# Column upsampling as two 64-row tiles of 138 columns, images in pairs

## The chip, the cores and the metric

The kernel runs on one core of a Trainium2 chip. The metric is the device time of one execution in microseconds (us). Five engines work side by side: TensorE (PE, with its weight loads shown as PEld), VectorE (DVE), ScalarE (ACT), GpSimd (POOL) and the queue of SyncE (SP). They wait for one another through semaphores.

## The reference, cut to what matters

The input is x, 8 batches of 128 channels of 128 x 128 pixels, in float32. Two layers follow each other; the change lies in the first.

```python
x = x + filtered_lrelu(gn(x), f)     # layer 0
x = x + spectral_conv(gn(x), ...)    # layer 1: rfft2, contraction of low modes, irfft2

def filtered_lrelu(x, f):            # f has 12 taps
    y = conv(x, 2 * f, along H, up=2)     # rows 128 -> 266
    y = conv(y, 2 * f, along W, up=2)     # columns 128 -> 266
    y = where(y >= 0, y, 0.01 * y)
    y = conv(y, f, along H, down=2)       # 266 -> 128
    return conv(y, f, along W, down=2)    # 266 -> 128
```

Each of the four filters is a multiplication by a banded matrix. The upsampling matrix is 128 x 266; its row i is nonzero in columns 2i to 2i + 11 alone. So its first 64 rows reach columns 0 to 137, and its last 64 rows reach columns 128 to 265.

## The kernel before, in words

Three stages run one after the other: phase1 (layer 0 and the forward transform of layer 1), phase2 (the contraction) and phase3 (the inverse transform and the last sum). The change is in phase1.

phase1 walks over 256 quads of four images each (4 channels of one batch), one quad per **step**. Loops hold eight steps in their body, with k = 4 to 11; at the end of the body the loop goes back. After each batch of 32 quads a block of spectra (`spectra`, L456) stands between two steps.

In a step, quad q is upsampled while quad q - 1 is downsampled. Matrix products are in split float16: a value is a high and a low half, and a product is three matmuls (high x high, high x low, low x high; `pairs`, L318). PSUM is a ring of four pairs of banks (`ring`, 2 x 512 float32 per pair); `pair_of(k, u)` gives the pair for the u-th use in a step, so that consecutive uses take the pairs in turn. PE's order within a step is written out (L385): 

- `up_cols` for images 0 and 1 (L401, L405): each image gives two output tiles t of 128 rows x 266 columns, in the two banks of one pair. Each tile is three matmuls with 128 rows of contraction (A as weights) that stream all 266 columns of the matrix `uth`. Six matmuls per image, one increment of `p_s2` at the end.
- `down_rows` (L414) of the quad before: 48 matmuls on Y and six on Yt, into one pair. It waits until DVE has taken A's low half of images 2 and 3 from this pair (`e_al`, L407), and for each image until POOL has made Y's low half (`e_yl`).
- `tails` (small leftovers Yb, Yc, At), then `up_rows` of the next quad's first two images (L430, from POOL's g).
- `up_cols` for images 2 and 3 (L433, L436). The pair of image 2 is free when DVE has made Yf of image 1 (`e_yf`); the pair of image 3 is the one that `down_rows` has written, and is free when DVE has made Z's low half from it (`e_zl`, L435).
- `up_rows` of the next quad's other images (L443), `down_cols` on Z, and `row_transform` for the spectra.

ACT reads a pair of `up_cols` as `L = 0.01 * y` (`sloped`, L534), DVE makes `Yf = max(y, L)` (L704), and ACT (odd images) or POOL (even images, L276) makes Y's high half in float16. POOL makes the low halves of all four (L283), one for Yt (L289), and g, the normalized quad after next (L249). In every fourth step (k % 4 = 2) POOL makes the variance for the next four quads as well (L255), before it goes on to images 2 and 3. ACT and DVE make Z's high and low halves from `down_rows` (L555, L718), and A's from `up_rows` (L528, L684).

phase2 has matmuls of another form that matter for comparison: `build` (L1128) contracts over 64 rows, in turn on rows 0 to 63 and 64 to 127, with 128 columns, and the two halves write different banks. They are followed by matmuls over all 128 rows (L1141).

Of the kernel before, what the change touches and what calls it, by code (L numbers as in the profile page):

```python
# [24 lines left out]
B, C, H, W = 8, 128, 128, 128  # L25
TAPS = 12
UPS = 2 * H + TAPS - 2
TAIL = UPS - 2 * 128
IMGS = 4
QUADS = C // IMGS  # L30
NQ = B * QUADS
LO = 64
HI0 = (128 - TAPS + 2) // 2
TL0 = (256 - TAPS + 2) // 2
TLN = H - TL0
TR = IMGS * TAIL
MODES = 64
# [4 lines left out]
UNITS6 = 16  # L42
# [10 lines left out]
def wait(eng, sem, n):  # L53

    if isinstance(n, int) and n <= 0:
        return
    eng.wait_ge(sem, n)  # L57
# [22 lines left out]
def phase1(nc, x, ut_d, dt_d, dtail_d, mask_d, dfth_d, dftw_d, ones_d, x1, spec):  # L80
    with ExitStack() as ctx:
# [3 lines left out]
        def sem(name):  # L85
            return ctx.enter_context(nc.semaphore(name))

        ring = ctx.enter_context(nc.psum_tensor("ring1", [128, 4, 2, 512], F32))
# [11 lines left out]
        uth = sb("uth", [128, 2, UPS], F16)  # L100
        dth = sb("dth", [128, 2, LO + H - HI0], F16)
        dtailh = sb("dtailh", [TR, 2, IMGS * TLN + TLN], F16)
        A = sb("A", [128, 2, 2, IMGS, UPS], F16)
# [37 lines left out]
        g_ok = sem("g_ok")  # L141
        p_s1, p_s2, p_s3, p_tl, p_s4, p_s5, p_s6 = [sem(n) for n in ("p_s1", "p_s2", "p_s3", "p_tl", "p_s4", "p_s5", "p_s6")]
        p_st, p_st2 = sem("p_st"), sem("p_st2")
        e_ah, e_al, e_at = sem("e_ah"), sem("e_al"), sem("e_at")
        e_l, e_lt = sem("e_l"), sem("e_lt")
        e_yf, e_yha, e_yhp, e_yl = sem("e_yf"), sem("e_yha"), sem("e_yhp"), sem("e_yl")
        e_ytf, e_yth, e_ytl, e_yb, e_yc = [sem(n) for n in ("e_ytf", "e_yth", "e_ytl", "e_yb", "e_yc")]
        e_zh, e_zl, e_zth, e_ztl = sem("e_zh"), sem("e_zl"), sem("e_zth"), sem("e_ztl")
        e_x1, e_g, e_p6, e_s6 = sem("e_x1"), sem("e_g"), sem("e_p6"), sem("e_s6")
# [10 lines left out]
        def pair_of(k, u):  # L160
            return (9 * k + u) % 4
# [155 lines left out]
        def _(pe):  # L317
            def pairs(out, data, const, start=False, stop=False):  # L318
                for n, (v, c) in enumerate(((0, 0), (0, 1), (1, 0))):
                    mm = pe.matmul(out, data(v), const(c), start=(start and n == 0), stop=(stop and n == 2),  # L320
                                   skip_group_check=True)
                return mm
# [3 lines left out]
                    mm = pe.matmul(ring[:, pr, m, 0:UPS], g[:, k % 2, 2 * n + m, :], ut[:], start=True, stop=True)  # L326
                mm.then_inc(p_s1, 1)

            def up_cols(k, m, pr):
                for t in range(2):  # L330
                    mm = pairs(ring[:, pr, t, 0:UPS], lambda v: A[:, k % 2, v, m, 128 * t:128 * t + 128],
                               lambda v: uth[:, v, :], start=True, stop=True)
                mm.then_inc(p_s2, 1)

            def x_sums(h, pair):

# [48 lines left out]
            def step(q, k, up=True, nxt=True, down=True, rows=True, next_half=None, batch=None, after=None):  # L385
                e, o = k % 2, 1 - k % 2
                pr = [pair_of(k, u) for u in range(9)]
# [7 lines left out]

                if up:
                    pe.wait_ge(e_al, 2 * q + 1)
                    wait(pe, e_yf, 4 * q - 1)
                    if after is not None:
                        pe.wait_ge(e_s6, UNITS6 * after + 13)  # L400
                    up_cols(k, 0, pr[0])  # L401
                    wait(pe, e_yf, 4 * q)
                    if after is not None:
                        pe.wait_ge(e_s6, UNITS6 * after + 14)
                    up_cols(k, 1, pr[1])  # L405
                if up:
                    pe.wait_ge(e_al, 2 * q + 2)  # L407
                else:
# [21 lines left out]
                    up_rows(q + 1, k + 1, 0, pr[4])  # L430
                if up:
                    pe.wait_ge(e_yf, 4 * q + 2)
                    up_cols(k, 2, pr[5])  # L433
                    if down:
                        pe.wait_ge(e_zl, q)  # L435
                    up_cols(k, 3, pr[6])  # L436
                if nxt:
                    pe.wait_ge(e_ytf, q + 1)
                    if down:
# [76 lines left out]
        def _(act):  # L516
# [13 lines left out]
            def step(q, k, up=True, nxt=True, down=True, rows=True, j5=None, next_half=None, batch=None):  # L530
                e, o = k % 2, 1 - k % 2
                pr = [pair_of(k, u) for u in range(9)]

                def sloped(m, u):  # L534
                    act.wait_ge(p_s2, 4 * q + m + 1)
                    wait(act, e_yf, 4 * q + m - 1)
                    act.activation(L[:, m % 2], ring[:, pr[u], :, 0:UPS], ACT.Copy, scale=SLOPE).then_inc(e_l, 1)  # L537

# [951 lines left out]
```

## Time and profile before

| | us |
|---|---|
| median of 3 runs (5276.94 to 5283.75) | 5283.1 |
| span of the profiled execution, first to last instruction | 5274.8 |
| PE busy | 4858.2 (92%) |
| DVE busy | 4012.8 (76%) |
| ACT busy | 3413.0 (65%) |
| POOL busy | 2969.9 (56%) |

The page gives the profiled execution by its span; the time of that execution with what lies around it is not on it, and is taken to be that of the runs. phase1 takes the first 2800 us of the span, phase2 lies from there to about 4800, phase3 is the rest. In phase1 alone PE is busy for 2661.0 of 2800 us, POOL for 2303.2, DVE for 2209.4 and ACT for 1977.4. Busy time of PE is modelled: matmuls overlap, and the distance from one start to the next tells more than the length of one.

### The profile page before, as it was taken

The page shows a single profiled execution, that of the slowest core. Times are in us where ns is not written, and L with a number is a line of the kernel's source. Part 1 is how long each engine was busy: PE and PEld are TensorE (multiplying, and loading weights), DVE is VectorE, ACT ScalarE, POOL GpSimd, SP SyncE. Part 2 cuts the span into 40 slices and gives each one's busy share as a digit, 9 for nine tenths or more (in the row PEclk, how much of TensorE's full clock was granted, in tenths as well). Part 3 has the DMA queues.
Part 4 walks back from the last instruction along what each step waited for, and adds up shares of the span by engine and source line. Part 5 has one row for each costly group of instructions (what it writes and reads, how often), then busy time and mean ns, then how long its engine had stood idle before and what let it go on. Part 6 is the DMA issues. An engine that isn't in the chain of part 4 may idle for free. (4 is left out here: it accounts for less than half of the span.)

```text
span 5274.8 us, 209562 instructions
## 1 busy us (share of the span) xinstructions
PE 4858.2 (92%) x83744; PEld 4311.7 (82%) x83744; DVE 4012.8 (76%) x6181; ACT 3413.0 (65%) x6422; POOL 2969.9 (56%) x3014
## 2 busy tenths in 40 slices
PE   8999999999999999999996689889898998988999
PEld 6888888888888888888886688888888888888999
DVE  6787777877877778778786888888888888883333
ACT  6767767767677677676773566666666666663332
POOL 7968969969689699696991333333333333330000
PEclk9999999999999999999997899999999999999999
DMA  1131131131311311313114122222222222227999
GB/s 53 54 109 55 50 110 54 51 109 54 106 57 51 110 54 50 109 54 106 58 48 146 49 79 76 68 80 64 80 75 68 80 64 80 74 69 307 420 421 398
DMA packets 606585, 553.09 MB, mean 105 GB/s; under 512 B 14900, under 2 KB 540084, under 8 KB 589364
## 3 DMA queue, kind: packets, MB, share of 16 engines
q1 hardware_dynamic: 606132, 546.48, 31.4%
q8 instruction: 354, 5.80, 0.5%
q14 instruction: 99, 0.81, 0.0%
HBM read 277.99 MB, written 268.44 MB: 104 GB/s over the span
## 5 line engine op out<-in xcount | busy, mean ns | idle before, releaser
L1227 DVE TENSOR_TENSOR Ml<-ring,Mh 128x1024 f16<-128x1024 f32 x1024 | 1198.9, 1218 | 201.5 <-ACT Mh L1194 193.6
L283 POOL TENSOR_TENSOR Y<-Yf,Y 128x532 f16<-128x532 f32 x1024 | 1207.1, 1200 | 48.0 <-ACT Y L541 5.1
L1194 ACT ACTIVATE Mh<-ring 128x1024 f16<-128x1024 f32 x1024 | 986.6, 1022 | 301.6 <-PE ring L1128 301.0
L1128 PE MATMUL ring<-wcur,b_hi 64*128 64x128 f16 x16384 | 749.1, 217 | 175.9 <-DVE Ml L1227 136.6
L1128 PEld LDWEIGHTS ring<-wcur,b_hi 64*128 64x128 f16 x16384 | 610.0, 94 | 248.0 <-DVE Ml L1227 154.3
L320 PE MATMUL ring<-uth,A 128*128 128x266 f16 x6144 | 788.6, 277 | 1.0 <-DVE Yf L704 0.5
L704 DVE TENSOR_TENSOR Yf<-ring,L 128x532 f32<-128x532 f32 x1024 | 690.7, 709 | 118.6 <-ACT L L537 94.5
L1128 PE MATMUL ring<-wcur,b_lo 64*128 64x128 f16 x8192 | 715.8, 216 | 0.0
L320 PEld LDWEIGHTS ring<-uth,A 128*128 128x128 f16 x6144 | 599.3, 98 | 137.8 <-issue 3.2
L537 ACT ACTIVATE L<-ring 128x532 f32<-128x532 f32 x1024 | 600.6, 605 | 37.8 <-issue 15.9
L326 PE MATMUL ring<-ut,g 128*128 128x266 f32 x2048 | 576.2, 404 | 50.6 <-POOL g L249 50.6
L684 DVE TENSOR_TENSOR A<-ring,A 128x532 f16<-128x532 f32 x512 | 363.9, 711 | 247.1 <-ACT A L528 241.4
L249 POOL TENSOR_SCALAR g<-xb,rstd,nmr 128x512 f32<-128x512 f32 x256 | 537.6, 2100 | 18.8 <-POOL nmr L245 18.6
L1082 POOL COPY wcur<-w_hi 128x128 f16 (+1 forms) x128 | 37.6, 294 | 869.0 <-PE ring L1128 803.7
L276 POOL CAST Y<-Yf 128x532 f16<-128x532 f32 x512 | 321.2, 627 | 327.9 <-DVE Yf L704 325.4
L1153 PE MATMUL ring<-pout,am 128*128 128x256 f32 x2048 | 477.5, 386 | 8.6 <-DVE pout L1235 0.9
L1141 PE MATMUL ring<-xs,Mh 128*128 128x32 f16 x8192 | 446.0, 177 | 37.9 <-DVE pout L1235 32.8
L1141 PEld LDWEIGHTS ring<-xs,Mh 128*128 128x128 f16 x8192 | 420.4, 96 | 69.0 <-DVE pout L1235 43.8
L326 PEld LDWEIGHTS ring<-ut,g 128*128 128x128 f32 x2048 | 351.3, 191 | 152.2 <-issue 103.5
L541 ACT ACTIVATE Y<-Yf 128x532 f16<-128x532 f32 x512 | 329.0, 643 | 225.8 <-DVE Yf L704 225.0
L1143 PE MATMUL ring<-xs,Ml 128*128 128x16 f16 x8192 | 440.5, 169 | 0.0
L1153 PEld LDWEIGHTS ring<-pout,am 128*128 128x128 f32 x2048 | 380.0, 190 | 72.9 <-DVE pout L1235 19.4
(140 smaller groups left out, 9848.9 us busy)
## 6 DMA issues: line engine op xcount, KB each, us to landing
xb<-in_x SPq DMA_DIRECT2D x128, 512.0 KB, 4.3
x<-x1b SPq DMA_DIRECT2D x64, 1024.0 KB, 6.8
spec<-sp_out SPq DMA_DIRECT2D x256, 256.0 KB, 3.5
xin<-spec SPq DMA_DIRECT2D x128, 512.0 KB, 6.4
fd<-ft SPq DMA_DIRECT2D x128, 512.0 KB, 4.2
F<-fd SPq DMA_DIRECT2D x64, 1024.0 KB, 20.1
xq<-x SPq DMA_DIRECT2D x64, 1024.0 KB, 16.9
out<-yq SPq DMA_DIRECT2D x64, 1024.0 KB, 18.6
```

The costliest lines, as they stand in the source:

```text
L249: pool.tensor_scalar(g[:, k % 2].rearrange("p i w -> p (i w)"), xb[:, k % SLOTS].rearrange("p i w -> p (i w)"), rstd[:, k // HALF % 2, k % ...
L283: pool.tensor_tensor(Y[:, e, 1, m], Yf[:, m], Y[:, e, 0, m], ALU.subtract).then_inc(e_yl, 1)
L320: mm = pe.matmul(out, data(v), const(c), start=(start and n == 0), stop=(stop and n == 2), skip_group_check=True)
L326: mm = pe.matmul(ring[:, pr, m, 0:UPS], g[:, k % 2, 2 * n + m, :], ut[:], start=True, stop=True)
L537: act.activation(L[:, m % 2], ring[:, pr[u], :, 0:UPS], ACT.Copy, scale=SLOPE).then_inc(e_l, 1)
L704: dve.tensor_tensor(Yf[:, m], ring[:, pr[u], :, 0:UPS], L[:, m % 2], ALU.max).then_inc(e_yf, 1)
L1128: mm = pe.matmul(ring[:, UNIT_PAIR[n], t, 128 * k:128 * k + 128], b[r, z, 4 * u + k, :], wcur[r, z, w, :], start=(part == 0), stop=(part = ...
L1141: pe.matmul(o, Mh[:, z, y, :], xs[:, z, y].rearrange("p v r b -> p (v r b)"), start=True, stop=False)
L1143: mm = pe.matmul(o[:, 0:16], Ml[:, z, y, :], xs[:, z, y, 0].rearrange("p r b -> p (r b)"), start=False, stop=True)
L1153: mm = pe.matmul(ring[:, AUX, bank, 256 * z:256 * z + 256], am[:, z, r, C * u:C * u + C], pout[:, z, r, 4 * h:4 * h + 4, :].rearrange("p b ...
L1194: act.activation(hi, ps, ACT.Copy).then_inc(e_hi, 1)
L1227: dve.tensor_tensor(lo, ps, hi, ALU.subtract).then_inc(e_lo, 1)
```

## The change

`up_cols` now takes two images at once. Each matmul over 128 rows and 266 columns becomes two matmuls over 64 rows and 138 columns: rows 0 to 63 with columns 0 to 137, and rows 64 to 127 with columns 128 to 265. The two of a couple write different banks (tiles t) of the image's pair. After three couples the two halves swap banks, so that each bank gets both. In between stand the first three couples of the other image. Before an image's second half PE waits for both matmuls that ended its first half, by a new semaphore `p_half` on which each of the two counts. `p_s2` is now counted twice per image, and ACT's wait is written accordingly. PE waits for the pairs of both images before it starts the first of the two: for `e_yf` of the step before (images 0 and 1), and for `e_yf` and `e_zl` (images 2 and 3).

```diff
-            def up_cols(k, m, pr):
-                for t in range(2):
-                    mm = pairs(ring[:, pr, t, 0:UPS], lambda v: A[:, k % 2, v, m, 128 * t:128 * t + 128],
-                               lambda v: uth[:, v, :], start=True, stop=True)
-                mm.then_inc(p_s2, 1)
+            def up_cols(q, k, first, prs):
+                for swap in range(2):
+                    for n, pr in enumerate(prs):
+                        if swap == 1:
+                            pe.wait_ge(p_half, 8 * q + 2 * (first + n) + 2)
+                        for part, (v, c) in enumerate(((0, 0), (0, 1), (1, 0))):
+                            for half in range(2):
+                                t = half ^ swap
+                                rows, cols = slice(64 * half, 64 * half + 64), slice(128 * half, 128 * half + UPT)
+                                mm = pe.matmul(ring[:, pr, t, cols],
+                                               A[rows, k % 2, v, first + n, 128 * t:128 * t + 128], uth[rows, c, cols],
+                                               start=(swap == 0 and part == 0), stop=(swap == 1 and part == 2),
+                                               skip_group_check=True)
+                                if part == 2:
+                                    mm.then_inc(p_s2 if swap else p_half, 1)
...
                     pe.wait_ge(e_al, 2 * q + 1)
-                    wait(pe, e_yf, 4 * q - 1)
-                    if after is not None:
-                        pe.wait_ge(e_s6, UNITS6 * after + 13)
-                    up_cols(k, 0, pr[0])
                     wait(pe, e_yf, 4 * q)
                     if after is not None:
                         pe.wait_ge(e_s6, UNITS6 * after + 14)
-                    up_cols(k, 1, pr[1])
+                    up_cols(q, k, 0, (pr[0], pr[1]))
...
                     pe.wait_ge(e_yf, 4 * q + 2)
-                    up_cols(k, 2, pr[5])
                     if down:
                         pe.wait_ge(e_zl, q)
-                    up_cols(k, 3, pr[6])
+                    up_cols(q, k, 2, (pr[5], pr[6]))
...
-                    act.wait_ge(p_s2, 4 * q + m + 1)
+                    act.wait_ge(p_s2, 8 * q + 2 * m + 2)
```

UPT is 138.

## Rows read from the trace of the kernel before

**Rows 1.** The page, TensorE's granted clock in 40 slices (9 is full)
```profile
PEclk9999999999999999999997899999999999999999
```
**Rows 2.** Windows, busy us (x instructions) of PE, PEld, DVE, ACT, POOL; clock; DMA
```profile
1200.00:1500.00 300.00, 286.77 (x3827) 247.58 (x3825) 237.75 (x408) 209.89 (x459) 239.43 (x262) 0.99 0.27 77
```
**Rows 3.** Lines by form, 300 to 1500 us: busy, mean ns, idle before
```profile
L320 PE MATMUL ring<-uth,A 128*128 128x266 f16 x2567 | 331.4, 278 | 0.0
```
**Rows 4.** Timeline of PE, step k = 8: start, length, line, tiles, count
```profile
1043.16 1.63 PE L320 MATMUL ring<-dth,Y 128*128 128x64 f16 x48
1044.73 0.31 PE L320 MATMUL ring<-dtailh,Yt 40*128 40x20 f16 x6
1045.18 0.34 PE L320 MATMUL ring<-dth,Yb 128*40 128x64 f16 x6
...
1046.06 1.16 PE L326 MATMUL ring<-ut,g 128*128 128x266 f32 x4
1047.06 1.53 PE L320 MATMUL ring<-uth,A 128*128 128x266 f16 x12
1048.43 1.06 PE L326 MATMUL ring<-ut,g 128*128 128x266 f32 x4
```
**Rows 5.** The same view, the start of the next step's down_rows
```profile
1052.68 1.63 PE L320 MATMUL ring<-dth,Y 128*128 128x64 f16 x48
```
**Rows 6.** Timeline of DVE, step k = 8
```profile
1044.70 0.22 DVE L691 TENSOR_TENSOR Yc<-Yt,mask 40x80 f16<-40x80 f16 x1
...
1046.13 1.23 DVE L718 TENSOR_TENSOR Z<-ring,Z 128x1024 f16<-128x1024 f32 x1 [0.60 <-ACT Z L555]
...
1048.87 1.33 DVE L704 TENSOR_TENSOR Yf<-ring,L 128x532 f32<-128x532 f32 x2 [0.25 <-ACT L L537]
...
1051.42 0.71 DVE L684 TENSOR_TENSOR A<-ring,A 128x532 f16<-128x532 f32 x1
```
**Rows 7.** Timeline of ACT, step k = 8
```profile
1045.07 1.02 ACT L555 ACTIVATE Z<-ring 128x1024 f16<-128x1024 f32 x1 [0.72 <-PE ring L320]
...
1048.25 1.09 ACT L537 ACTIVATE L<-ring 128x532 f32<-128x532 f32 x2
```
**Rows 8.** Timeline of POOL, g of steps k = 5 to 9; idle before
```profile
1023.11 2.08 POOL L249 TENSOR_SCALAR g<-xb,rstd,nmr 128x512 f32<-128x512 f32 x1
...
1028.44 0.69 POOL L289 TENSOR_TENSOR Yt<-Ytf,Yt 40x266 f16<-40x266 f32 x1 [0.23 <-ACT Yt L570]
...
1034.27 2.15 POOL L249 TENSOR_SCALAR g<-xb,rstd,nmr 128x512 f32<-128x512 f32 x1 [0.30 <-POOL nmr L245]
...
1043.13 2.08 POOL L249 TENSOR_SCALAR g<-xb,rstd,nmr 128x512 f32<-128x512 f32 x1
...
1052.80 2.08 POOL L249 TENSOR_SCALAR g<-xb,rstd,nmr 128x512 f32<-128x512 f32 x1
```
**Rows 9.** Timeline of POOL, g of steps k = 11 and 4, the loop's return between
```profile
1003.50 2.09 POOL L249 TENSOR_SCALAR g<-xb,rstd,nmr 128x512 f32<-128x512 f32 x1
...
1013.87 2.08 POOL L249 TENSOR_SCALAR g<-xb,rstd,nmr 128x512 f32<-128x512 f32 x1
```
**Rows 10.** Timeline of PE just after the loop's return (k = 4)
```profile
1004.98 0.79 PE L320 MATMUL ring<-dth,Y 128*128 128x69 f16 x20 [0.43 <-issue]
```
**Rows 11.** Timeline of phase2, 64-row couples on PE, and who feeds and follows them
```profile
3498.93 1.23 DVE L1227 TENSOR_TENSOR Ml<-ring,Mh 128x1024 f16<-128x1024 f32 x1 [0.23 <-ACT Mh L1194]
...
3500.21 0.29 PE L1128 MATMUL ring<-wcur,b_hi 64*128 64x128 f16 x4 [1.57 <-DVE Ml L1227]
...
3500.84 0.22 PE L1128 MATMUL ring<-wcur,b_lo 64*128 64x128 f16 x2
...
3501.12 1.02 ACT L1194 ACTIVATE Mh<-ring 128x1024 f16<-128x1024 f32 x1 [1.31 <-PE ring L1128]
...
3502.18 0.22 PE L1128 MATMUL ring<-wcur,b_lo 64*128 64x128 f16 x2
3502.33 0.19 PE L1141 MATMUL ring<-xs,Mh 128*128 128x32 f16 x1
```

More of the change, by code:

```diff
@@ L29 @@
 IMGS = 4
+UPT = H + TAPS - 2
 QUADS = C // IMGS
@@ L143, in phase1 @@
         p_st, p_st2 = sem("p_st"), sem("p_st2")
+        p_half = sem("p_half")
         e_ah, e_al, e_at = sem("e_ah"), sem("e_al"), sem("e_at")
```

## The prediction

> **What bounds the kernel now.** I read the page first: TensorE's clock stands at its upper level, 2.4 GHz, in nearly every slice of phase1 [rows 1], so its matmuls can be priced at one speed. Then the windows: in 300 us of phase1 PE is busy for 287, while POOL and DVE have 239 and 238 and ACT 210 [rows 2]. PE looks like the bound, with POOL next. The groups by line say the same of the matmuls that change: no idle time before 2567 of them [rows 3]. The timelines show how firm that is. In an ordinary step PE goes from one down_rows to the next in 1052.68 - 1043.16 = 9.52 us [rows 4, 5], its pieces joined end to end but for 0.14 us before Yb. POOL's g comes 8.86 us after the one before where POOL alone sets the pace (1034.27 to 1043.13), and 9.67 us where it waits for PE (1043.13 to 1052.80) [rows 8]. The step with the variance is POOL's: 1023.11 to 1034.27, 11.16 us, with two short waits in it. So of four steps one is POOL's, one goes at POOL's 8.86, and two go at PE's pace. Only those two, and what becomes of them, can give time back: the room is under 1 us per step, however fast the new matmuls are.
>
> **The new block on PE.** Now 12 matmuls of 266 columns take 1048.43 - 1047.06 = 1.37 us, 114 ns each [rows 4]. They become 24 matmuls with 24 weight loads, in 12 couples. The nearest row is phase2's build: from 3500.84 to 3502.18 lie 24 couples of 64 rows and 128 columns, 55.8 ns per couple [rows 11], so both halves run side by side, weight loads included. Between 128 and 266 columns a couple or matmul grows by 58 ns, so 138 columns cost about 60 ns.
>
> - Twelve couples: 0.72 us.
> - Changing between 64 and 128 rows: after build's last couple the next matmul starts 3502.33 - 3502.18 = 0.15 us later instead of 0.056, so 0.095 more [rows 11]. Twice per block: 0.19.
> - The wait between the halves. The first image's last couple starts at 0.12 and ends 0.22 later (the length of a matmul of 128 columns there), at 0.34. After the two counts of a couple ACT starts 3501.12 - 3501.06 = 0.06 us after the end; PE behind DVE's Ml starts 3500.21 - 3500.16 = 0.05 after it [rows 11]. PE behind itself isn't in the trace: from below 0.06; from above the 0.26 between Yc's end at 1044.92 and PE's 1045.18, where several waits follow each other [rows 4, 6]. I take 0.09, since here one wait stands ahead of one matmul. So the second half starts at 0.43 instead of 0.36, a stall of 0.07. The other image's first half is ready at 0.30 + 0.22 + 0.09 = 0.61, just when its turn comes: no stall. Behind this wait stand the rest of the block and all of PE's later work; ACT's L of both images waits for them.
>
> The block is 0.72 + 0.19 + 0.07 = 0.98 us instead of 1.37. Two per step would take 0.78 from PE's 9.52.
>
> **What takes some of it back.** Images 2 and 3 now wait together for Z's low half, which only image 3 needed. In the trace Z's low half ends at 1046.13 + 1.23 = 1047.36, and image 2 starts at 1047.06 [rows 4, 6]: PE will stand there for 0.35 us, with up_rows, down_cols, the row transform and the next quad's first block queued behind. That makes a loop through four engines. Counted from the end of Z's low half:
>
> - PE starts the block at 0.05; image 2's last couple starts at 0.05 + 0.43 + 0.12 = 0.60 and ends at 0.82; ACT can read it at 0.88. ACT itself is ready at 0.89: from its Z (1045.07) to L (1048.25) it needs 3.18 us, and Z's low half ends 2.29 after the first of these [rows 6, 7].
> - DVE's Yf of image 2 follows 0.62 later (1048.87), at 1.51. A's low half of images 2 and 3 starts 2.55 after that (1051.42) and takes 0.71 [rows 6]: 4.77. down_rows may start at 4.82.
> - PE itself: block over at 0.05 + 0.79 + 0.095 = 0.94; up_rows to the next quad's block 2.88 (1052.68 - 1.37 - 1048.43); that block 0.98: 4.80. So both arrive together, at 4.82.
> - down_rows to Yt 1.57, to ACT's Z 0.34, to DVE's Z 1.06, its length 1.23 [rows 4, 6, 7]: 9.02.
>
> The ordinary step becomes 9.02 us instead of 9.52. POOL stays under it with 8.86. Next to be late is g: its end comes 1052.80 + 2.08 - 1048.87 = 6.01 after Yf [rows 6, 8], so at 7.52; up_rows wants it at 4.82 + 1046.06 - 1043.16 = 7.72 [rows 4].
>
> Costed at nothing: waiting for both Yf of the step before (they end at 1.51 + 1.33 = 2.84, the block starts at 3.82); the counts on p_s2 (image 0 comes to ACT 0.05 later, image 1 earlier); the wait for the later spectrum unit, seven times in the run, which image 1 had already, with down_rows waiting for the one after it (without that cover half a block each, 3 us in all).
>
> **The sum.** Steps come in groups of four, of two kinds that alternate; 256 steps give 31 of each between the ends. In the kind of [rows 8] the two PE steps go from 9.67 and 9.52 to 9.02: 1.15. In the variance step PE's tails come earlier, and POOL's wait of 0.23 before Yt goes: 1.38 together. In the other kind the body returns to its start: g to g takes 1013.87 - 1003.50 = 10.37 [rows 9], 0.85 over an ordinary step, and PE shows 0.43 us idle for which nothing but the issue is named [rows 10]. PE had worked off what it held. The new block has 48 more instructions to fetch and works faster, so the stall grows: by nothing at best, by what two blocks save (0.78) at worst. I take the middle, 10.3: 0.07 saved there, 0.22 in the next step (9.24 from 1013.87 to 1023.11 [rows 8, 9]), 0.23 in the variance step: 0.52. All together 31 x (1.38 + 0.52) = 59 us. The profiled span of 5274.8 becomes 5216; the runs' median is 8.3 above that span, so 5224.
>
> **Rivals.**
>
> *POOL's floor.* If PE and the loop fall under 8.86 in every step, also where the body returns, a group takes 10.93 + 3 x 8.86 = 37.5 us, 1.8 and 2.1 less than now: 31 x 3.9 = 121, so 5162. For it: POOL's steps already run without a gap. Against: the loop's 9.02 has four engines' full durations in it.
>
> *Most of it is eaten.* If the loop is 0.3 to 0.5 longer than counted, an ordinary step stays at 9.3 to 9.5. At 9.35 the first kind saves 0.72, the other nothing: 31 x 0.6 = 20, so 5264 or closer to now. For it: two images are held for one bank pair; every link was priced from another place.
>
> *PE is slow to pass a wait: slower.* Three links of the loop are waits of PE (Z, swap, A). If each takes the 0.26 us seen at Yb instead of 0.05 to 0.09, the step is 9.02 + 0.21 + 0.17 + 0.21 = 9.61. It decides from about 0.17 extra per wait, where the step is back at 9.52. At 9.61 the first kind still gains about 0.2 by the variance step; in the other the stall at the return stands on top (9.61 + 0.85 + 0.78 = 11.2 for 10.37, 0.4 in the next step): 1.0 lost. 31 x 0.8 = 25 more: 5308. Against: one wait ahead of one matmul took 0.05.
>
> *The halves don't run side by side: slower.* Then 24 matmuls of 60 ns and the switches are 1.63 us, PE needs 0.05 + 1.54 + 2.88 + 1.63 = 6.10 to down_rows and the step 10.3: 31 x (1.4 + 1.9) = 102, so 5385. Against: phase2's couples at 55.8 ns. The Trainium skill speaks for it in "TensorE: Matmul & The Clock Gate", section "Back-to-back issue gap": a sustained stream of weight load and matmul at 128 columns is given 81 ns per matmul. By that, an estimate, 24 matmuls would be 1.94 us without the switches and the change would lose. The trace has 28 ns per matmul of this very form, and I go by it.
>
> **Chances.** Forecast (5195 to 5260) 0.58; POOL's floor 0.12; most of it eaten 0.14; slow waits 0.10; not side by side 0.06. Runs tell about 0.2% apart, here 10.6 us. Faster by more: the first two and a third of the third, 0.75. Within: 0.11. Slower: 0.14. The range of 8 in 10 goes from the floor to the middle of the third and fourth, 5160 to 5295.
>
> **What would show it.** After the change: couples on `uth,A` 60 ns apart; a block of 0.98 us; one gap of 0.07 in it; an idle PE before the second block, ended by DVE's Z (L718); 9.0 us from down_rows to down_rows; POOL's wait before Yt gone in the variance step; a longer issue gap after the return. The forecast is wrong if the gap between the halves is over 0.2 us, if couples stand 100 ns or more apart, or if the ordinary step stays at 9.5 with PE idle for longer than the blocks save.

## The result: slower by half a per cent, and the profile after

The changed kernel takes 5313.56 us in the median (5308.43 to 5323.89, 5 runs) beside 5283.10 (5276.94 to 5287.39): ratio 1.0057, 95% interval 1.0043 to 1.007. Forecast were 5224 us and a range that ended at 5295. The profiled span grew from 5274.8 to 5307.4, and all of that lies in phase1: DVE's last Z of it comes at 2829.9 us instead of 2797.3.

From the page of the changed kernel, its engines and two of its groups (busy, mean ns | idle before, what ended it):

```profile
span 5307.4 us, 223586 instructions
PE 4757.2 (90%) x89888; PEld 4110.2 (77%) x89888; DVE 4019.1 (76%) x6181; ACT 3406.9 (64%) x6422; POOL 2960.0 (56%) x3014
L342 PE MATMUL ring<-uth,A 64*128 64x138 f16 x12288 | 512.3, 225 | 39.3 <-issue 27.4
L328 PE MATMUL ring<-ut,g 128*128 128x266 f32 x2048 | 625.4, 430 | 60.8 <-POOL g L251 60.8
```

PE is busy for 101 us less, and yet the end comes later: 27.4 of the 39.3 us of idle time ahead of the new matmuls are put down to "issue", that is, PE waited for nothing the profile shows. Phase1 as one window, before and then after (PE, PEld, DVE, ACT, POOL; granted clock; DMA):

```profile
0.00:2797.00 2797.00, 2659.80 (x36081) 2288.35 (x36081) 2207.88 (x3790) 1976.98 (x4342) 2303.22 (x2500) 1.00 0.25 71
```
```profile
0.00:2830.00 2830.00, 2558.81 (x42225) 2085.82 (x42225) 2213.14 (x3791) 1971.71 (x4343) 2293.22 (x2500) 0.98 0.25 70
```

The mean clock fell as well. Of stretches at its lower level (1.2 of 2.4 GHz) the trace of before has 23.9 us in phase1, that of after 139.9.

To see which steps lost, take the interval from DVE's Z in one step to its Z in the next, for each place in the loop body (medians, and the sum over the whole run of after minus before):

| interval, step k to k+1 | before us | after us | sum over the run us |
|---|---|---|---|
| 8 to 9 | 9.52 | 9.34 | -6.7 |
| 9 to 10 | 9.52 | 9.34 | +1.5 |
| 10 to 11 | 9.86 | 9.98 | +2.4 |
| 11 to 4, the body's return | 10.88 | 12.32 | **+37.8** |
| 4 to 5 | 9.32 | 9.44 | +6.7 |
| 5 to 6 | 9.52 | 9.25 | -7.6 |
| 6 to 7 | 9.86 | 9.98 | +3.3 |
| 7 to 8, the variance | 10.31 | 9.81 | -4.9 |

The return is where the time went. PE's timeline over one of the inner loop's returns after the change (start, length, line, tiles, count, idle before):

```profile
849.58 1.16 PE L406 MATMUL ring<-dfth,x1b 128*128 128x128 f32 x8
852.51 0.97 PE L342 MATMUL ring<-uth,A 64*128 64x138 f16 x24 [1.78 <-issue]
853.42 0.97 PE L322 MATMUL ring<-dth,Y 128*128 128x64 f16 x26
855.00 0.85 PE L322 MATMUL ring<-dth,Y 128*128 128x64 f16 x22 [0.61 <-issue]
```

No semaphore ends either gap. The view of the loop's own line has the reason among PE's sequencer rows: durations of the branch that closes the inner loop, ns, as least / median / most. Of 21 executions 14 jump back; the seven that fall through are the short ones. Before, then after:

```profile
L174 PEldq COMPARE_BRANCH  x21: 80/353/402, 138.7 to 2407.6; - x21
```
```profile
L176 PEldq COMPARE_BRANCH  x21: 87/3002/3337, 137.1 to 2430.8; - x21
```

The jump back took 0.35 us and now takes 3.0. The outer loop's six jumps stayed at 0.35 to 0.38 us, one of them at 1.03; the rest loop's two went from 367 and 460 ns to 2563 and 2903.
### The profile page after: what moved, and what is told of

Read it like the earlier page. It is cut to its first block and busy times, and to the rows that moved or that the text cites. A ratio compares the mean times of both kernels' runs of the same rounds, so it can differ in the third digit from the quotient of the medians.

```text
span 5307.4 us, 223586 instructions
## 1 busy us (share of the span) xinstructions
PE 4757.2 (90%) x89888; PEld 4110.2 (77%) x89888; DVE 4019.1 (76%) x6181; ACT 3406.9 (64%) x6422; POOL 2960.0 (56%) x3014
## 5 line engine op out<-in xcount | busy, mean ns | idle before, releaser
L328 PE MATMUL ring<-ut,g 128*128 128x266 f32 x2048 | 625.4, 430 | 60.8 <-POOL g L251 60.8
L342 PE MATMUL ring<-uth,A 64*128 64x138 f16 x12288 | 512.3, 225 | 39.3 <-issue 27.4
L251 POOL TENSOR_SCALAR g<-xb,rstd,nmr 128x512 f32<-128x512 f32 x256 | 533.4, 2084 | 18.8 <-POOL nmr L247 18.6
L342 PEld LDWEIGHTS ring<-uth,A 64*128 64x128 f16 x12288 | 370.6, 95 | 219.0 <-issue 141.4
L328 PEld LDWEIGHTS ring<-ut,g 128*128 128x128 f32 x2048 | 362.9, 197 | 192.5 <-issue 118.3
L322 PE MATMUL ring<-dth,Y 128*128 128x64 f16 (+1 forms) x12288 | 444.4, 196 | 62.0 <-POOL Y L285 33.9
L322 PEld LDWEIGHTS ring<-dth,Y 128*128 128x128 f16 x12288 | 402.1, 98 | 105.6 <-POOL Y L285 41.8
```

Of the source, the lines that this page charges most:

```text
L251: pool.tensor_scalar(g[:, k % 2].rearrange("p i w -> p (i w)"), xb[:, k % SLOTS].rearrange("p i w -> p (i w)"), rstd[:, k // HALF % 2, k % ...
L342: mm = pe.matmul(ring[:, pr, t, cols], A[rows, k % 2, v, first + n, 128 * t:128 * t + 128], uth[rows, c, cols], start=(swap == 0 and part ...
```

## The experiments

Theories, as the expectations name them: **A**, the longer body (some 2690 of PE's instructions for 2265, a weight load counted as two, for itself and its matmul) is too long for its hint; **B**, code arrives when it arrives, and PE just gets there sooner; **C**, the loss lies in the blocks, in the common wait for Z; **D**, the hint stands too early; **E**, the code's place decides. "Inner" and "rest" are the two loops over the body, "outer" the one around them.

**The price of a jump that is not served.** The kernel before, without hints on the inner loops:

```
-  return nc.Fori(0, end, engines=ON_PE, hint_back_edge=True)
+  return nc.Fori(0, end, engines=ON_PE)
```

> The kernel before, matmuls untouched, with the hint for the inner loops' return taken out. Theory A: the 16 taken branches go from 0.35 to about 3 us without any change of the matmuls; 16 times 2 to 3 us give 5310 to 5335. Theory B: a slower PE hides the fetch, the time rises by under 10 us. Theory C says nothing of it.

5335.26 beside 5285.51, ratio 1.0095 (1.0079 to 1.0111).

```profile
L174 PEldq COMPARE_BRANCH  x21: 79/3355/3886, 139.0 to 2460.0; - x21
```

16 jumps of 3.3 to 3.9 us cost 49.8 us, 3.1 each: all that each takes beyond 0.35 us is lost. By this price the changed kernel's 16 slow jumps are worth more than its whole loss.

**A later hint (A, D).** The inner loops' hint at the head of the fifth step, in the changed kernel and in the one before; then at the head of the eighth step:

```
   for k in range(8):
       q = 8 * t + 4 + k
+      if k == 4 and mark is not None:          # 7 in the third kernel
+          mark.append(pe.mark_branch_hint_location())
```

> The changed kernel, with one edit: PE's hint for the loop's return stands at the head of the fifth of the eight steps instead of at the head of the body. Theory A (the hint at the body's head no longer serves a body of some 2660 PE instructions, so the branch back waits 2.6 to 3.3 us for code, 16 times, and the clock is halved after it): the taken branch goes back to about 0.35 us, the step over the return from 13.5 to about 11, and the time falls by 40 to 50 us to 5262 to 5274. Theory B (the code arrives when it arrives, and PE, being faster, only gets to the return earlier): the branch stays near 3 us and the time at 5305 to 5320. Theory C (the loss lies in the blocks themselves, at the wait for both banks): as B, with the branch cured and the time still above 5300.

> The kernel before with the hint moved to the fifth step, as the control for the first run. Theory A: the branch takes 0.35 us there already, so nothing changes: 5278 to 5288. If the place of the hint has a worth of its own, it shows here: under 5272.

> The changed kernel with the hint at the head of the eighth step, some 330 PE instructions and 9 us ahead of the branch back. Theory D (a hint brings the loop's head only when PE's instruction store doesn't hold it any more; at the fifth step it still does, and loses it before the branch): the branch takes 0.35 us, the step over the return falls from 12 to 14 us to 10 or 11, the time by 35 to 50 us to 5263 to 5280. Theory E (the position of the body in the code decides, by what was shifted): the branch stays near 3 us, 5305 to 5325. Theory B (the code arrives when it arrives): as E.

5318.93, ratio 1.0057 (1.0041 to 1.0073); 5280.62, 0.9991 (0.9981 to 1.0001); 5313.08, 1.0057 (1.0045 to 1.007). In the changed kernel the inner and the rest loops' jumps keep 2.4 to 3.3 us wherever the hint stands, in the other 0.35 to 0.40 (one of 16 has 0.66). D falls, and a hint that is merely forgotten over a long body does too.

**Half of the change.** Images 0 and 1 alone by the new block (a body of 2458), then images 2 and 3 alone (2466). The edit of the first, where up_one holds the six matmuls of 266 columns that one image had before:

```
+                    up_one(k, 2, pr[5])
                     if down:
                         pe.wait_ge(e_zl, q)
-                    up_cols(q, k, 2, (pr[5], pr[6]))
+                    up_one(k, 3, pr[6])
```

> The change for images 0 and 1 alone; images 2 and 3 as before, so no common wait for Yf and Z, and a body of about 2460 PE instructions, between the two. Theory A: if the size up to which the hint serves lies above that, the branch takes 0.35 us and the time is 5262 to 5280; if below, near 3 us and 5300 to 5320. Theory C: the ordinary step falls to 9.1 to 9.2 us since the wait for Z is gone, against 9.25 to 9.34 with the whole change; without C it stays at 9.25 or more.

> The change for images 2 and 3 alone (with the common wait for Yf and Z), images 0 and 1 as before; a body of about 2460 PE instructions. The return: 0.35 us, as in the run with images 0 and 1 alone, if the size of the body decides. The ordinary step: with the common wait costing PE more than the block saves (0.35 us of standing for 0.39 saved) 9.4 to 9.55; the time 5270 to 5290.

5292.97, ratio 1.0008 (0.9997 to 1.0019); 5298.18, 1.0039 (1.0026 to 1.0052). The first kernel's inner loop, and then its rest loop, which holds the same body:

```profile
L176 PEldq COMPARE_BRANCH  x21: 87/357/396, 138.2 to 2419.0; - x21
...
L181 PEldq COMPARE_BRANCH  x3: 88/2182/2247, 2612.9 to 2775.0; - x3
```

The second kernel shows the same split: 342 to 405 ns in the inner loop, 2472 and 2642 in the rest loop. One body, one hint, two answers in one run: its length alone can't be what decides, nor how fast PE gets there. What differs is where the copy lies. The ordinary step is 9.60 us in the first of the two kernels and 9.59 in the second, longer than before (9.52): C's 9.1 to 9.2 for the first, which has no common wait for Z, did not come, nor did the 9.4 to 9.55 for the second. The Trainium skill, "Runtime: NRT & Kernel Launch", section "Instruction fetch mechanics", says that code is fetched in blocks of 256 instructions, in sequence, and that a taken branch with its target outside of the blocks at hand must wait for a fetch; of hints it says nothing. The traces agree on that wait: every jump of 2 us or more had a packet of code on its way (below). I took its 256 as a trial period. Counted up to the branch, the remainder by 256 is 80 (inner), 69 (outer), 31 (rest) before: served. In the half kernels it is 115 and 126 (inner) and 43 and 62 (outer), mostly served, and 198 and 227 (rest), not. After the change: 91 (outer) served, 189 and 221 not. This is theory E.

**The loops' heads moved to the start of a block** (E):

```
+  head_slot={mybir.EngineType.PE: 0}
```

> The changed kernel with the heads of PE's inner loops laid on the start of a block of 256 instructions; the hint stays at the head of the body. Theory E: the branch takes 0.35 us, 5263 to 5280. Theory D: the body is as long as before, so the branch stays near 3 us and the time at 5305 to 5325.

5309.12, ratio 1.005 (1.0037 to 1.0063). Inner jumps take 1.1 to 2.0 us instead of 3.0, the outer loop's 2.6 to 2.8 instead of 0.37, and a new jump into each loop 2.9 or more (0.4 at the first of the eight). Place moves the price about, but this mends nothing.

**The common wait for Z (C).** The eighth-step kernel with the wait for Z put between the first halves of images 2 and 3:

```
+                        if swap == 0 and n == 1 and between is not None:
+                            pe.wait_ge(*between)
```

> As the first run, and the wait for Z's low half stands between the first halves of images 2 and 3 instead of ahead of both. If the common wait for both pairs is a link of the ordinary step's loop (theory C), the step falls from 9.25 to 9.34 by 0.1 to 0.2 us and the time by another 10 to 25 us under the first run; if the loop runs by ACT and A's low halves, as the trace of the changed kernel suggests (L of image 2 starts right behind ACT's Yt), by under 5 us.

5339.94, ratio 1.0115 (1.01 to 1.0129). The ordinary step stays at 9.34 and 9.25. C falls. What is worse in its trace lies elsewhere: inner and rest jumps of 2.8 to 3.8 us, and 215 us of phase1 at the lower clock (157 without the finer wait).

**Moving the code, first try.** Register instructions at the start of PE's program:

```
+                for _ in range(n): nc.regs_alu(pad, pad, 1, op=ALU.add)
                 pe.wait_ge(c_ld, 16 * len(ld_consts))
```

> 192 register instructions that do nothing stand at the very start of TensorE's program, where it waits for its constants anyway; every later instruction of the changed kernel is the same, 192 places further on. Places are TensorE's recorded instructions (a weight load counted as two) up to a branch, divided by 256, the remainder. The changed kernel's inner return stands at 189 and moves to about 125, its outer one from 91 to 27, the rest loop's from 221 to 157. Theory E (the place of the code decides whether a hinted return is served; 31 to 126 were, 187 to 227 weren't): inner returns 0.35 us (2.6 to 3.3 before the shift), the outer and the rest loop's open; the 14 inner returns give back some 2.5 to 3 us each, 35 to 42 us: 5268 to 5282 in all, a little faster than the kernel before (5283). Theory A (the body is too long for its hint): branches stay at 2.6 to 3.3 us, 5309 to 5320. Theory B (code arrives when it arrives): the same as A.

> As the run with 192 idle instructions, with 96: the changed kernel's inner return moves from 189 to about 29, the rest loop's from 221 to 61, the outer one from 91 to 187. Theory E: rest loop's two returns 0.35 to 0.45 us, the inner ones 0.35 too if 29 is still among the served places, the seven outer ones, served before the shift, now 2 to 3.3 us. In all 35 to 45 us less from inner and rest, 15 to 21 us more from the outer: 5285 to 5300. Theories A and B: no branch changes its time, 5309 to 5320.

> As the run with 192 idle instructions, with 168: the inner return moves to about 101, the rest loop's to 133, the outer one to 3. Theory E: inner returns 0.35 us; if the served places reach from 31 to somewhere between 126 and 187, the rest loop's too; the outer one at the start of a block is open. 5265 to 5285. Theories A and B: 5309 to 5320.

> The kernel before with 109 idle instructions at the start of TensorE's program: no matmul, wait or order is changed. Its inner return moves from 80 to about 189 (where the changed kernel has it), the outer one from 69 to 178, the rest loop's from 31 to 140. Theory E: the 14 inner returns rise from 0.35 to some 3 us, the seven outer ones too if 178 is not served; 14 to 21 times 2.5 to 3 us, so 35 to 60 us more than the kernel before: 5318 to 5343. Theories A and B: no change, 5276 to 5290.

5324.03, 5322.13, 5326.31 and 5279.88; ratios 1.0071 (1.0057 to 1.0084), 1.0076 (1.0062 to 1.009), 1.0082 (1.0068 to 1.0096) and 0.9999 (0.999 to 1.0008). No branch changed, which would be E's end, but the traces count 223586 and 209562 instructions, as without the additions: they aren't in the program, and nothing was moved. The four are repeats, and tell nothing of E.

**Moving it with instructions that stay.** Small matmuls near the start, where PE waits for GpSimd's first g:

```
                 x_sums(0, 0)
+                for _ in range(96):             # 48; 54 in the kernel before
+                    pe.matmul(ring[:, 3, 0, 0:16], uth[:, 0, 0:128], uth[:, 0, 0:16], start=True, stop=True)
                 pe.wait_ge(g_ok, 1)
```

> 96 small matmuls (16 columns, into bank columns that nothing reads) stand near the start of TensorE's program, behind the first statistics, where it waits some 6 us anyway; with their weight loads they are 192 places, and every later instruction of the changed kernel is the same. Places are TensorE's recorded instructions (a weight load counted as two) up to a branch; the remainder by 256 is named. Inner return 189 to 125, outer 91 to 27, rest loop's 221 to 157. Theory E (the place decides: 31 to 126 were served, 187 to 227 weren't): the 14 inner returns 0.35 us in place of 2.6 to 3.3, 35 to 42 us back, 5268 to 5285. Theory A (the body is too long to be served): no branch changes, 5309 to 5325.

> The kernel before with 54 such small matmuls, 108 places: no other instruction is changed. Inner return 80 to 188 (where the changed kernel has it), outer 69 to 177, rest loop's 31 to 139. Theory E: 14 inner returns at some 3 us in place of 0.35, and the seven outer ones where 177 isn't served: 35 to 60 us more than the kernel before, 5318 to 5343. Theory A: no change, 5276 to 5290.

> The changed kernel with 48 such small matmuls, 96 places: inner return 189 to 29, rest loop's 221 to 61, outer 91 to 187. Theory E: the inner and the rest loop's returns 0.35 us, the seven outer ones, served so far, 2 to 3 us. Theory A: outer 0.35, the others 2.4 to 3.3 as they are.

5305.68, ratio 1.0039 (1.0026 to 1.0053); 5317.87, ratio 1.0065 (1.0048 to 1.0082); and 5272.2 in a single run. First the branches of the changed kernel moved by 192 (inner, rest), then those of the kernel before moved by 108 (inner, outer, rest):

```profile
L176 PEldq COMPARE_BRANCH  x21: 88/357/417, 138.8 to 2428.4; - x21
...
L181 PEldq COMPARE_BRANCH  x3: 88/362/367, 2626.2 to 2782.9; - x3
```
```profile
L174 PEldq COMPARE_BRANCH  x21: 80/2955/3329, 138.9 to 2449.3; - x21
...
L70 PEldq COMPARE_BRANCH  x7: 83/3222/3678, 413.5 to 2560.0; - x7
...
L179 PEldq COMPARE_BRANCH  x3: 80/360/372, 2638.5 to 2795.4; - x3
```

This is the pair that decides. With not one matmul of the loop touched, the changed body's jumps fall from 3.0 to 0.36 us, and the old body's rise from 0.35 to 3.0 and cost 35.5 us (5317.87 - 5282.41). A and B fall; E holds for these jumps. The kernel before had been lucky with its place; the change moved its code out of it.

One thing goes against E's forecast of 5268 to 5285 for the first. Its seven passes out of the inner loop, where the branch isn't taken, now look like this on PE:

```profile
297.03 0.86 PE L342 MATMUL ring<-uth,A 64*128 64x138 f16 x19
300.94 0.50 PE L342 MATMUL ring<-uth,A 64*128 64x138 f16 x5 [3.06 <-issue]
301.38 2.86 PE L322 MATMUL ring<-dth,Y 128*128 128x64 f16 x48
```

A stall of 3.06 us in the middle of a block, ended by nothing shown, and behind it down_rows takes 2.86 us instead of 1.64 (below): the window right after it has the granted clock at its lower level.

```profile
301.40:306.00 4.60, 4.60 (x68) 3.87 (x67) 1.86 (x4) 2.39 (x6) 1.09 (x1) 0.50 0.02 4
```

Neither kernel has a stall of that length there unmoved. The seven add up to 20.4 us (1.91 to 3.10 each), two more of 2.2 us stand behind the outer and the rest loop, and phase1 has 177 us at the lower clock. What the jumps gave back went there. The two half kernels lose time at the same passes: 11.3 to 14.5 us from Z to Z, where the kernel before has 10.3 to 10.9.

**All branches at places that were served.** 73 small matmuls at the start and 20 each in two steps of the part behind the inner loop; then 22 at the start and 25 each in the two steps of every body in which PE waits for g (fill counts those of a step):

```
+                for _ in range(fill):
+                    pe.matmul(ring[:, pr[3], 0, 480:496], uth[:, 0, 0:128], uth[:, 0, 0:16], start=True, stop=True)
                 if down:
                     pe.wait_ge(e_yb, 2 * q)
```

> The changed kernel with its branches moved to places that were served: 73 small matmuls near the start, and 20 each in two steps of the part behind the inner loop (seven times run, in stretches where TensorE waits 0.5 us or more before its tails). The inner return comes to 79 and the outer to 61, near where the kernel before has them (80, 69); the rest loop's to 191, not served, 2 x 2.5 us. Theory E with fall-through: as in the kernel before, where both stood near there, 0.35 us for all 21 and no stall of 2 to 3.3 us behind the loop's end. From the changed kernel moved by 96, whose single look gave 5272 with 38 us in 20 branches and 18 us of stalls without a wait: 31 and some 15 us less, 5 more for the rest loop: 5225 to 5250, faster than both kernels. Rival (the fetch of code is what is short, and what is taken from the branches comes back as stalls elsewhere): 5270 to 5310.

> As the placed kernel, with 22 small matmuls near the start and 25 each in the two steps of every body in which TensorE waits for GpSimd's g (1.2 us between two matmuls): inner return 77, outer 79, rest loop's 53. They fill 0.67 us of that idle time. Theory E: 0.35 us for all 23 returns; and if the idle time is what halves the clock in the step behind it (11.2 us in place of 9.8 in 8 to 20 of 32 steps), those steps stay at 9.8: 5215 to 5240, 5 to 15 us below the placed kernel. If the filling only pushes the tails and the clock stays as it is: as placed or up to 10 us above. Rival as for placed: 5270 to 5310.

5287.78, ratio 1.0008 (1.0 to 1.0017), and 5308.42, ratio 1.0047 (1.0034 to 1.006). Both miss. The placed kernel's inner, outer and rest branches, and one of its passes out of the inner loop:

```profile
L176 PEldq COMPARE_BRANCH  x21: 87/357/412, 136.9 to 2408.9; - x21
...
L71 PEldq COMPARE_BRANCH  x7: 83/458/1557, 404.4 to 2525.4; - x7
...
L181 PEldq COMPARE_BRANCH  x3: 88/2887/2907, 2608.4 to 2769.0; - x3
```
```profile
647.02 1.92 PE L322 MATMUL ring<-dth,Y 128*128 128x69 f16 x31 [2.96 <-issue]
```

The inner jumps came back as reckoned, and the rest loop's at 191 didn't, also as reckoned. But the outer loop's six took 0.36 to 1.56 at 61, and seven stalls put down to issue, 2.4 to 3.0 us each and 18.8 together, came up again, six behind the inner loop and one behind the outer, where the kernel before has none with its branches at nearly the same places (80, 69). In the second kernel jumps of all three loops took 0.36 to 1.77 us at places of 52 to 79, all within what had been served. So the branch's place alone is not the rule; something else comes in, and these runs don't show what. Nor did filling 0.67 us of PE's idle time keep the clock up: 160 us at the lower level, for 164 in the placed kernel.

**The lowest time again.**

> The changed kernel moved by 96 places once more, now timed in rounds: its one look gave 5272.2 us beside 5282.4 of the kernel before, with inner returns of 0.6 to 2.2 us, outer ones of 2.2 to 2.8 and the fewest stretches at half clock of the changed kernels. If that look is its level: 5265 to 5280, ratio 0.997 to 0.999, faster than both kernels. If the look was a lucky one, as the level of the placed kernel suggests (5272 to 5293 in 12 runs): 5280 to 5295, no difference from the kernel before.

5282.73, ratio 1.0 (0.999 to 1.001): the single run of 5272 was a low one. Inner jumps of 0.45 to 2.0 us, and outer ones, at 187, at 2.2 to 2.9:

```profile
L176 PEldq COMPARE_BRANCH  x21: 87/573/2017, 140.8 to 2414.7; - x21
...
L71 PEldq COMPARE_BRANCH  x7: 83/2663/2943, 410.6 to 2527.1; - x7
```

This is the best version of the change: 48 idle matmuls make it 31 us faster than as it was put, and level with the kernel before. None beats that one.

**What a slow jump waits for.** The page lists packets of 16 KB on a queue of the kind instruction, 354 before and 411 after. Between two inner jumps there are 10 of them before and 12 after, so the body is fetched anew in every pass. During the slow jump of the timeline above (window 849.2 to 852.1 of the kernel after) one of them moves; around the jump at 842.93 in the kernel before (840.5 to 843.6) none does. The DMA view, before and then after:

```profile
DMA packets 0, 0.00 MB, mean 0 GB/s; under 512 B 0, under 2 KB 0, under 8 KB 0
```
```profile
q8 instruction: 1, 0.02, 2.1%
```

The traces of all 20 kernels, before, after and the runs above, hold 448 taken jumps of these loops. In none of the 198 under 0.5 us was such a packet on its way; in each of the 187 of 2 us and more one was; and for each of the 63 between, one had started 0.4 to 2.2 us ahead of the jump. All these 250 jumps end 1.33 to 1.53 us after their packet has landed. The stalls behind a loop end 1.2 to 1.6 us after one, too, all nine in the kernel moved by 192 and all seven in the placed one. So a served jump is one whose code was fetched before it, and a slow one waits for its code. That the packet holds the jump's target is argued from its time; the trace doesn't give its address.

## Why the prediction was wrong, by its own steps

**The step that failed** is the one on the return: "so the stall grows: by nothing at best, by what two blocks save (0.78) at worst. I take the middle, 10.3". The intervals over an inner return are 13.4 to 13.7 us in the median, where 10.8 to 10.9 stood, and 16 jumps cost some 2.65 us more each. The 0.43 us of idle time in [rows 10] was read as a stall that scales with how fast PE works. What a jump costs hangs on whether its code has been fetched, and so on where the code lies, and that was no term of the sum. The row for it stood in the trace of before, 353 ns on the branch, and I hadn't opened it.

Neither [rows 9] nor [rows 10] shows a return. The branch there wasn't taken; PE ran straight on into the part behind the inner loop:

```profile
L174 PEldq COMPARE_BRANCH  x1: 80/80/80, 1000.8 to 1000.8; - x1
```

The 0.43 us end 1.4 us after an instruction packet that landed at 1003.55, so this was a wait for code as well. From Z to Z such a pass out of the inner loop takes 9.81 us in the median after the change, where 10.55 stood (10.91 at this one): what the forecast let grow became shorter, and the taken jumps, of which it had no row, cost the time.

**The new block** came out as priced. The couples' starts in the block at 906.26 are 0, 0.070, 0.132, 0.191, 0.250 and 0.312 us, then 0.445: couples 0.058 to 0.070 apart (0.060 forecast), and 0.133 to the second half, a stall of 0.075 (0.07 forecast). From the last couple at 0.757 to the next matmul at 0.91 lie 0.15, as in [rows 11]. The block takes 0.91 us (0.98 forecast, 1.37 before, [rows 4]); over all 512 blocks of phase1 the medians are 0.061 per couple, 0.133 and 0.91. So the halves do run side by side, 29 to 31 ns per matmul in most couples; the 81 ns of the Trainium skill's "TensorE: Matmul & The Clock Gate", section "Back-to-back issue gap", don't hold for matmuls that share the array in couples here, and that rival is out.

**The ordinary step** is 9.34 us or 9.25 where 9.02 were forecast. PE in one step after the change:

```profile
901.83 1.64 PE L322 MATMUL ring<-dth,Y 128*128 128x64 f16 x48
...
904.28 0.34 PE L322 MATMUL ring<-dth,Yb 128*40 128x64 f16 x6 [0.57 <-DVE Yc L700]
...
905.16 1.16 PE L328 MATMUL ring<-ut,g 128*128 128x266 f32 x4
906.26 0.98 PE L342 MATMUL ring<-uth,A 64*128 64x138 f16 x24
907.17 1.16 PE L328 MATMUL ring<-ut,g 128*128 128x266 f32 x4
...
911.17 1.03 PE L322 MATMUL ring<-dth,Y 128*128 128x64 f16 x28
```

DVE and then ACT in the same step:

```profile
902.51 1.37 DVE L713 TENSOR_TENSOR Yf<-ring,L 128x532 f32<-128x532 f32 x2
903.80 0.22 DVE L700 TENSOR_TENSOR Yc<-Yt,mask 40x80 f16<-40x80 f16 x1
...
904.81 1.23 DVE L727 TENSOR_TENSOR Z<-ring,Z 128x1024 f16<-128x1024 f32 x1 [0.18 <-ACT Z L564]
...
907.85 1.33 DVE L713 TENSOR_TENSOR Yf<-ring,L 128x532 f32<-128x532 f32 x2
...
910.40 0.71 DVE L693 TENSOR_TENSOR A<-ring,A 128x532 f16<-128x532 f32 x1
```
```profile
903.75 1.02 ACT L564 ACTIVATE Z<-ring 128x1024 f16<-128x1024 f32 x1 [0.29 <-PE ring L322]
...
906.37 0.61 ACT L537 ACTIVATE A<-ring 128x532 f16<-128x532 f32 x1 [0.55 <-PE ring L328]
906.88 0.41 ACT L579 ACTIVATE Yt<-Ytf 40x266 f16<-40x266 f32 x1
907.21 1.12 ACT L546 ACTIVATE L<-ring 128x532 f32<-128x532 f32 x2
```

Most links hold: down_rows to DVE's Z 2.98 us (2.97 forecast), L to Yf 0.64 (0.62), Yf to A 2.55 (2.55), A's end to down_rows 0.06 (0.05). The one that doesn't is ACT between its Z and its L: 3.46 us instead of 3.18. ACT's L of image 0 now starts only as its block ends (at 901.87 us), so Yf of images 0 and 1 starts 0.68 us after down_rows, where it started 0.24 after it in the step of [rows 4]; Yc stands behind it on DVE and comes 1.97 us after down_rows (1.54 before, [rows 4, 6]); PE waits 0.57 for it ahead of Yb, up_rows moves back with it, and ACT waits 0.55 for up_rows ahead of its A, with Yt and L queued behind. The 3.18 had been taken as if it were ACT's own work. This is 0.28 of the missing 0.32, a term that was mis-sized. The stand of 0.35 us at the wait for Z, which the forecast wanted to see, is gone with it, since PE comes later: it waits for Z ahead of the new block 11 times in all of phase1, 5.6 us together. It is the forecast's rival "most of it is eaten", at a step of 9.3.

**The variance step** did what was said: POOL's Yt has no wait ahead of it, where [rows 8] had 0.23, and g to g takes 10.86 us instead of 11.16.

```profile
831.04 2.07 POOL L251 TENSOR_SCALAR g<-xb,rstd,nmr 128x512 f32<-128x512 f32 x1
...
836.09 0.69 POOL L291 TENSOR_TENSOR Yt<-Ytf,Yt 40x266 f16<-40x266 f32 x1
...
841.90 2.09 POOL L251 TENSOR_SCALAR g<-xb,rstd,nmr 128x512 f32<-128x512 f32 x1 [0.30 <-POOL nmr L247]
```

What wasn't foreseen: PE, faster now, stands idle there for 0.94 us until g comes, and in 8 of the 32 such steps the clock is at its lower level behind it; the step then takes 11.2 us instead of 9.8. One of them, PE's row and the window:

```profile
844.13 2.14 PE L328 MATMUL ring<-ut,g 128*128 128x266 f32 x4 [0.94 <-POOL g L251]
```
```profile
844.00:846.30 2.30, 2.17 (x8) 1.28 (x10) 1.14 (x3) 0.32 (x2) 2.21 (x3) 0.50 0.00 0
```

**The sum.** Taking for each of the eight intervals its lowest fifth, so as to leave out slow jumps and slow clock, a body takes 76.80 us after and 78.34 before: 1.54 less, times 32 is 49, an estimate. The forecast had 59. Of the 1.54, 1.09 lie in the seven intervals without the return (35 us); the rest hangs on what is taken for an undisturbed return. The kernel moved by 192, whose inner jumps are served, bears it out: 9.81 us over such a jump in eight of 14, and 11.2 in the other six, where the kernel before has 10.88. So the work saved is there, but that it comes near 59 is in part luck: the ordinary steps gave 0.32 less than forecast, the variance step and the return more.

By this estimate the measured +32.6 in phase1 is -49 and some 82 of stalls. By the kernel without hints, 16 jumps at 3.1 us make 50 of these. A second part lies behind the spectra, seven times in the run. PE stands there ahead of down_rows for DVE's copy of a spectrum unit for 1.41 to 1.69 us, where it was 0.12 to 0.71; PE's row behind one, before and then after:

```profile
741.68 1.64 PE L320 MATMUL ring<-dth,Y 128*128 128x64 f16 x48 [0.66 <-DVE sp_out L768]
```
```profile
746.93 1.64 PE L322 MATMUL ring<-dth,Y 128*128 128x64 f16 x48 [1.64 <-DVE sp_out L777]
```

This isn't the block's wait for the later unit, which the forecast costed at nothing: the block starts 0.21 us after the start of the spectra's last matmul (0.11 before), and down_rows' own wait is the same in both kernels. In all seven the copy itself is late: just ahead of it DVE now waits some 2 us for the DMA that empties its buffer, and the kernel before had no such wait at this copy. Why it moved isn't shown.

```profile
745.46 0.75 DVE L775 SCALAR_TENSOR_TENSOR sp_out<-ring,rs,psb 128x512 f32<-128x512 f32 x1 [2.07 <-DMA spec<-sp_out]
```

From the spectra's first matmul to that down_rows it takes 0.65 us more on average, 4.6 us in all. The intervals from step 9 to 10 agree with that in the main: they lost 1.5 and the 25 x 0.18 that their ordinary ones gained, 6.0 together. The remaining 25 or so are left for the steps at the lower clock; that this is their price wasn't tried by itself.

The rival "PE is slow to pass a wait" named 5308, near what was measured, for a reason that the traces refute: every median of the table but the return's is within 0.12 us of its old one or below it. Of the three waits it named, the one for A passes in 0.06 us and the one between the halves in 0.075, and the one for Z seldom holds PE up. (In POOL's floor the first kind of group saves 1.7 by the rows, not 1.8; nothing hangs on it.)

**What stays open.** What besides its place decides whether a jump's code, or the code behind a loop, is fetched in time, and why the clock falls after some idle stretches and not after others of the same length. Whether a place exists where the change keeps the 49 us of the estimate isn't known; of five other placements (aligned, by 96, by 192, placed, filled) the best two came out level with the kernel before.

## What to carry to other kernels

In a loop whose body is fetched anew in every pass, as here, look at the duration of the branch itself before and after an edit, and at the packets of the instruction queue in it: an edit that only adds instructions can cost more by where it puts the code than by what it does. Compare two versions at several places of their code (a few idle matmuls at the start, checked in the trace's count of instructions) before the difference is put down to the edit; here 36 us hung on 54 matmuls outside the loop. Before a row is read as a loop's return, see in the branch's own row that the jump was taken. And a chain's link that spans several operations of one engine isn't that engine's own work until the waits in it are named.

## What the runs showed of the hardware that was not expected

- A hinted jump back took 0.35 us or 2.2 to 3.8 us, with values between at some places, and moving the code by 96 to 192 instructions changes one into the other. A slow one ended 1.33 to 1.53 us after a 16 KB packet of the instruction queue had landed. At remainders by 256 of 61 to 157 the inner and the rest loops' jumps took 0.34 to 0.42 us in seven kernels; at 177 to 227 none was served; at 27 to 29 they took 0.45 to 2.2 us, and the outer loop's at 43 to 62 from 0.35 to 1.6. The aligned and the filled kernel break the rule, with 1.1 to 2.0 us at 129 and 0.4 to 1.8 at 77. The period of 256 is an assumption that orders these numbers; no run tested it.
- Code that runs straight on past a branch that isn't taken stalled for 1.9 to 3.1 us as well, put down to issue, until 1.2 to 1.6 us after such a packet (kernels moved by 192 and placed).
- Idle stretches of PE were often, not always, followed by half the clock: behind 10 of 16 slow jumps of the changed kernel, 15 of 20 of the kernel before moved by 108, and 12 of 61 waits of 0.7 to 0.94 us for g. 12 matmuls of 266 columns then take 2.84 us instead of 1.53. The kernel before, moved by 108, behind one of its slow jumps:

```profile
220.13 1.16 PE L392 MATMUL ring<-dfth,x1b 128*128 128x128 f32 x8
223.29 2.84 PE L320 MATMUL ring<-uth,A 128*128 128x266 f16 x12 [2.00 <-issue]
```
